# Five edits around the query, attention and expert stages of a two-layer float32 kernel

## What was changed

1. The ring of stored queries has four buffers instead of two, with four semaphores (both layers).
2. Where T is 4 (layer 1), the weights of pieces 2 and 3 and the statistics of group 1 are done before the first product is taken up, and the statistics of group g + 2 after the last product of group g; before, those of g + 1 came behind the first product of g.
3. At the start of an attention pass only the query loads of tile 0 are issued ahead; those of tiles 1 to 3 follow the key copies.
4. In the last attention pass, from the first slot that uses the odd score banks on, TensorE does the transposes of head k - 1 before the values of the group before.
5. In layer 1's expert stage w2's low part is made by VectorE, each one behind w1's.

```diff
+    Q_RING = 4
+    EARLY = T == CG
-        q_out = st.sb("q_out", [P, 2, CG, 2, NQ], F32R)
+        q_out = st.sb("q_out", [P, Q_RING, CG, 2, NQ], F32R)
@@ query stage, SyncE
-                        sp.dma_start(queries[:, bass.ds(g * CG, CG), t], f32(q_out[:, t % 2])).then_inc(q_stored[t % 2], 16)
+                        sp.dma_start(queries[:, bass.ds(g * CG, CG), t], f32(q_out[:, n % Q_RING])).then_inc(q_stored[n % Q_RING], 16)
@@ query stage, VectorE
                 weight_low(1)
+                if EARLY:
+                    weight_low(2)
+                    weight_low(3)
+                    group_stats(1)
...
-                        if n < 2:
+                        if n < 2 and not EARLY:
                             weight_low(2 + n)
-                        if t == 0 and g + 1 < NG:
+                        if t == 0 and g + 1 < NG and not EARLY:
                             group_stats(g + 1)
...
+                        if EARLY and t == T - 1 and g + 2 < NG:
+                            group_stats(g + 2)
@@ query stage, ScalarE
                 weight_high(1)
+                if EARLY:
+                    weight_high(2)
+                    weight_high(3)
+                    root(1)
...
                         if n >= 2:
                             act.wait_ge(q_lo_done, n - 1)
-                            act.wait_ge(q_stored[t % 2], n // 2 * 16)
+                        if n >= Q_RING:
+                            act.wait_ge(q_stored[n % Q_RING], n // Q_RING * 16)
...
+                        if EARLY and t == T - 1 and g + 2 < NG:
+                            root(g + 2)
@@ attention, order of a slot
                 return scores[:-1] + ahead + values + turn + behind + scores[-1:]
+            if last and engine == "pe":
+                return scores + ahead + turn + values + behind
             if engine == "pe":
                 return scores + ahead + values + turn + behind
@@ attention, SyncE
-                for t in range(TT):
-                    load_q(0, t)
+                load_q(0, 0)
                 if split_here:
                     load_ctx(1)
                     keep_parts(0, 0)
...
                     if u[3] and u[0] == "k":
                         move_low(slot_count(-1, u), u)
+                        if u[2] == 1:
+                            load_q(0, u[1] + 1)
@@ ffn_stage, GpSimd
-                w2_low(0, 0)
...
-                        if q < NQD - 1 or ahead(ep, last):
-                            w2_low(e * NQD + q + 1, (ep * NQD + q + 1) % 2)
@@ ffn_stage, VectorE
-                def w1_low(n, par, c):
+                def w_low(n, par, c):
                     dve.wait_ge(w1_hi_d, n * FQ + c + 1)
                     nc.vector.tensor_tensor(w1_lo[:, par, c], w1_raw[:, par, c], f32(w1_hi[:, par, c]),
                                             ALU.subtract).then_inc(w1_lo_d, 1)
+                    dve.wait_ge(w2_hi_d, n * FQ + c + 1)
+                    nc.vector.tensor_tensor(w2_lo[:, par, c], w2_raw[:, par, c], f32(w2_hi[:, par, c]),
+                                            ALU.subtract).then_inc(w2_lo_d, 1)
```

More of the change, by code:

```diff
@@ L195, in query_stage @@
         q_done, q_val_done, q_hi_done, q_lo_done = (st.sem(n) for n in ("q_done", "q_val_done", "q_hi_done", "q_lo_done"))
-        q_stored = [st.sem(f"q_stored{i}") for i in range(2)]
+        q_stored = [st.sem(f"q_stored{i}") for i in range(Q_RING)]
         def piece(p):
@@ L236, in _ @@
                                          first_pass[2].rearrange("(c p) n -> p c n", p=P)).then_inc(raw_in[1], 16)
-                for i in range(2):
-                    sp.wait_ge(q_stored[i], 16 * NG * T // 2)
+                for i in range(Q_RING):
+                    sp.wait_ge(q_stored[i], 16 * NG * T // Q_RING)
                 sp.wait_ge(ctx_in, 16 if split_here else 32)
@@ L295, in _ @@
                         val = q_val[:, t % 2].rearrange("p (b q) -> p b q", b=CG)
-                        nc.vector.tensor_tensor(q_out[:, t % 2, :, 1, :], val, f32(q_out[:, t % 2, :, 0, :]),
+                        nc.vector.tensor_tensor(q_out[:, n % Q_RING, :, 1, :], val, f32(q_out[:, n % Q_RING, :, 0, :]),
                                                 ALU.subtract).then_inc(q_lo_done, 1)
-                        if n < 2:
+                        if n < 2 and not EARLY:
                             weight_low(2 + n)
-                        if t == 0 and g + 1 < NG:
+                        if t == 0 and g + 1 < NG and not EARLY:
                             group_stats(g + 1)
@@ L343, in _ @@
                             act.wait_ge(q_lo_done, n - 1)
-                            act.wait_ge(q_stored[t % 2], n // 2 * 16)
+                        if n >= Q_RING:
+                            act.wait_ge(q_stored[n % Q_RING], n // Q_RING * 16)
                         nc.scalar.activation(q_val[:, t % 2], qp[n % 4][:], ACT.Identity, bias=bias_s[:, t:t + 1],
                                              scale=scale).then_inc(q_val_done, 1)
-                        nc.scalar.activation(q_out[:, t % 2, :, 0, :], qp[n % 4][:, :].rearrange("p (b q) -> p b q", b=CG), ACT.Identity,
+                        nc.scalar.activation(q_out[:, n % Q_RING, :, 0, :], qp[n % 4][:, :].rearrange("p (b q) -> p b q", b=CG), ACT.Identity,
                                              bias=bias_s[:, t:t + 1], scale=scale).then_inc(q_hi_done, 1)
-                        if n < 2:
+                        if n < 2 and not EARLY:
                             weight_high(2 + n)
-                        if t == 0 and g + 1 < NG:
+                        if t == 0 and g + 1 < NG and not EARLY:
                             root(g + 1)
@@ L1549, in gather @@
                         ).then_inc(gathered[par], 16)
[L1551 to L1555, removed]
                 gather(0)
                 gather(1)
-                w2_low(0, 0)
                 def program(e, ep, i, last):
-                    for q in range(NQD):
-                        if q == 0 and e + 2 < E:
-                            gather(e + 2)
-                        if q < NQD - 1 or ahead(ep, last):
-                            w2_low(e * NQD + q + 1, (ep * NQD + q + 1) % 2)
+                    if e + 2 < E:
+                        gather(e + 2)
                     wait_first(pool, scattered, e * (16 * NS), passed)
@@ L1629, in w1_low @@
                                             ALU.subtract).then_inc(w1_lo_d, 1)
+                    dve.wait_ge(w2_hi_d, n * FQ + c + 1)
+                    nc.vector.tensor_tensor(w2_lo[:, par, c], w2_raw[:, par, c], f32(w2_hi[:, par, c]),
+                                            ALU.subtract).then_inc(w2_lo_d, 1)
                 for c in range(FQ):
-                    w1_low(0, 0, c)
+                    w_low(0, 0, c)
                 x_low(0, 0)
@@ L1643, in program @@
                             if q < NQD - 1 or ahead(ep, last):
-                                w1_low(e * NQD + q + 1, (ep * NQD + q + 1) % 2, f)
+                                w_low(e * NQD + q + 1, (ep * NQD + q + 1) % 2, f)
                             if q == NQD // 2 and f == TURN_AT and ahead(ep, last):
```

## The program it belongs to

```python
x = x + L0_xattn(layernorm(x), ctx)   # inner 1024, 16 heads of 64
x = x + L0_ffn(layernorm(x))          # 8 experts of 512 -> 2048 -> 512, each takes its top 400 tokens, exact gelu
x = x + L1_xattn(layernorm(x), ctx)   # inner 512, 16 heads of 32
x = x + L1_ffn(layernorm(x))          # 8 experts of 512 -> 512 -> 512, up to 200 tokens each, relu, gated
# xattn: q = xn Wq + bq; k, v = ctx Wk + bk, ctx Wv + bv; softmax(q k / sqrt(hd)) v Wo + bo
```

## Where the time went without the edit

| | before |
|---|---|
| median of 3 runs | 4095.63 us |
| the profiled execution | 4087.65 us, span 4085.9 us, mean granted clock 0.941 |
| TensorE busy, whole span | 3687.8 us (90%) |
| VectorE / ScalarE / GpSimd busy | 2525.8 / 2020.1 / 261.4 us |
| 60 to 140 us (layer 0 queries) | TensorE busy 57.4 of 80, granted clock 0.85 |
| 2600 to 2700 us (layer 1 queries) | TensorE busy 50.6 of 100, granted clock 0.74 |
| 3955 to 4086 us (layer 1 experts) | TensorE busy 96.6 of 131, VectorE 76.4, ScalarE 54.8, GpSimd 74.1, clock 0.90 |
| 220 to 1540 us (layer 0 attention) | TensorE busy 1313.4 of 1320, clock 1.00 |
| GpSimd `w2_low` (L1554), 32 of them | 1369 ns each, 42.2 us |
| VectorE `w1_low` (L1628), 32 of them | 776 ns each, 24.7 us |
| VectorE `h_lo` of the layer 1 experts (L1641), 32 of them | 1087 ns each, 34.8 us |

### One profiled run, no edit

One profiled execution on the slowest core, in us unless ns is written; L12 is line 12 of the kernel. 1 busy time (PEld: TensorE's weight loads), 2 busy tenths in 40 slices (PEclk: granted clock), 3 DMA queues, 4 the chain that ended last, 5 costly groups with the idle time before them and its releaser, 6 DMA issues. The chain is left out here.

```text
span 4085.9 us, 58963 instructions
## 1 busy us (share of the span) xinstructions
PE 3687.8 (90%) x22074; PEld 3398.7 (83%) x22074; DVE 2525.8 (62%) x5028; ACT 2020.1 (49%) x4025; POOL 261.4 (6%) x215
## 2 busy tenths in 40 slices
PE   6899999999999999893799999579999999998757
PEld 6799999989999999762799999569999999997545
DVE  5377777666666666547444444337777777776555
ACT  3455555555555555411344454236666666655133
POOL 0000000000000000020021121000000000000235
PEclk9899999999999999895899999789999999997768
DMA  5544444444443434132444444332323233221454
GB/s 173 166 140 150 154 143 147 145 132 115 130 117 109 113 109 114 51 104 73 141 124 144 128 126 121 110 117 87 99 69 98 72 96 98 68 71 28 111 156 124
DMA packets 275604, 467.06 MB, mean 114 GB/s; under 512 B 49105, under 2 KB 185425, under 8 KB 263033
## 3 DMA queue, kind: packets, MB, share of 16 engines
q1 hardware_dynamic: 262264, 443.43, 35.4%
q0 software_dynamic: 13056, 19.86, 2.7%
HBM read 290.35 MB, written 101.76 MB: 96 GB/s over the span
## 5 line engine op out<-in xcount | busy, mean ns | idle before, releaser
L68 PE MATMUL a_up<-c_hi,weights 128*128 128x362 f32 (+1 forms) x3072 | 861.6, 335 | 19.0 <-DVE a_k_low L914 19.0
L856 ACT ACTIVATE a_probs<-a_sc,a_neg_max 100x722 f32<-100x722 f32 x501 | 432.7, 864 | 679.2 <-DVE a_neg_max L940 679.0
L68 PE MATMUL a_up<-weights,c_hi 128*121 128x512 f32 x2304 | 725.0, 396 | 0.0
L68 PEld LDWEIGHTS a_up<-c_hi,weights 128*128 128x128 f32 x3072 | 558.8, 190 | 20.5 <-DVE a_k_low L914 19.9
L68 PE MATMUL a_up<-c_lo,weights 128*128 128x362 f32 (+1 forms) x1536 | 505.2, 329 | 0.0
L68 PEld LDWEIGHTS a_up<-weights,c_hi 128*121 128x121 f32 x2304 | 423.0, 184 | 90.4
L68 PE MATMUL a_up<-weights,c_lo 128*121 128x512 f32 x1152 | 475.6, 413 | 13.7 <-PEq L108 12.0
L940 DVE TENSOR_REDUCE a_neg_max<-a_sc 100x1 f32<-100x722 f32 x501 | 452.5, 903 | 47.3 <-PE a_sc L784 47.0
L840 ACT ACTIVATE a_kx<-a_up,a_bk 128x362 fp32r<-128x362 f32 (+1 forms) x768 | 387.2, 560 | 147.4 <-PE a_up L68 147.1
L947 DVE TENSOR_TENSOR a_pt<-a_tp,a_pt 121x600 fp32r<-121x600 f32 x512 | 397.8, 777 | 59.7 <-ACT a_pt L862 51.0
L792 PE MATMUL a_tp<-ident,a_probs 100*121 100x100 f32 x3072 | 413.8, 272 | 13.6 <-DVE a_probs L932 13.6
(11 more groups left out here) (273 smaller groups left out, 6249.7 us busy)
## 6 DMA issues: line engine op xcount, KB each, us to landing
f_w_raw<-in_L_w SPq DMA_DIRECT2D x80, 1024.0 KB
c_hi<-ctx_parts SPq DMA_DIRECT2D x32, 1452.0 KB, 6.9
c_lo<-ctx_parts SPq DMA_DIRECT2D x32, 1452.0 KB, 11.7
a_q_in<-queries SPq DMA_DIRECT2D x512, 50.0 KB, 2.2
c_raw<-in_ctx_t SPq DMA_DIRECT2D x16, 1452.0 KB, 6.8
ctx_parts<-c_hi SPq DMA_DIRECT2D x16, 1452.0 KB, 5.0
ctx_parts<-c_lo SPq DMA_DIRECT2D x16, 1452.0 KB, 8.8
a_kx<-a_k_low SPq DMA_DIRECT2D x256, 90.5 KB, 2.2
```

The source lines that it names most:

```text
L68: last = nc.tensor.matmul(out, w, m, start=(first and n == 0), stop=(final and n == len(todo) - 1))
L856: nc.scalar.activation(probs[:, k % 2, 0:NK].rearrange("p (a n) -> p a n", a=2), scores_at(k, last)[0:NQ, :, 0:KH], ACT.Exp, bias=neg_max[ ...
```

## On the chip

Run time went down by 2.4%.

The changed kernel takes 3997.13 us, the median of four runs (3991.54 to 4003.13), against 4094.7 us of the kernel before (four runs, 4093.28 to 4099.96). The ratio is 0.9755 with a 95% interval of 0.9744 to 0.9767: 97.6 us saved, more than twice the 43 us that were forecast.

The account below looks back on a forecast made before the run. TensorE was taken as full over most of the span, with gains only where it waits; the terms summed to 47 us (4049 us), taken as 4053 us for overlaps or the weights' DMA, range 4033 to 4075.

Parts of the forecast that it names:

- Experts of layer 1: Layer 1's expert stage: w2 differences moved from GpSimd to VectorE end most of TensorE's 21.2 us wait for h_lo; 18 us.
- Queries of layer 1: Layer 1's query stage: statistics start about one product earlier, leaving 2 to 3 us of each 6.9 us wait; 12 us gained.
- Ring of four: Stored queries: ScalarE's 21.0 us mostly go, TensorE sees part of its 15.9 us wait for xt_lo; 8 us.
- Query loads behind key copies: Start of attention passes: copies cost TensorE 6.9 us, the context's transfers stay ahead; about 4 us over both layers.
- Last values behind transposes: Last attention passes: values fill part of the 9.6 us wait for scaled probabilities, next scores come later; 5 us, both layers.
- The way to the other side: TensorE's waits only change cause, VectorE's added 22 us land on the path, nothing else gained: 4117 us; slower given 0.01.

## Looking back

### Why the direction was right and the size too small

**The main cause of the outcome.** TensorE's waits shrank in five places, each where its edit acts, and three of the five were forecast at 17 to 38% of their size. By the profiles the ring of four gave 21.1 us (forecast 8), the order of loads and copies 23.8 us (9.8 and 14.0; forecast 4), the transposes ahead of the last values 18.9 us (11.1 and 7.8; forecast 5), the earlier statistics 14.1 us (forecast 12) and w2 on VectorE 16.5 us (forecast 18); stretches without an edit changed by 2.2 us in all, the other way. Built in alone, the first three saved 20.1, 14.5 and 17.5 us by the medians. The last two were not run alone. That the statistics made the layer 1 queries shorter rests on the ring alone having left them at 98.0 us, and the experts' saving on no other edit acting there; in the two kernels that have both edits these stretches take 83.1 and 83.7 us and 116.9 and 117.7 us, in the six without them 97.8 to 101.0 and 133.5 to 137.3 us. The forecast was 47 us as a sum, less 4 us for overlaps that the stretches do not show. It came to 4053 us with a range of 4033 to 4075; 3997.13 us lies 36 us below that range.

**Experts of layer 1: held.** The forecast was 18 us, because GpSimd's run of four differences holds up VectorE's h_lo (the low part of the experts' hidden values) and with it TensorE. Measured: 16.5 us. (The time of "some 15" us an expert was too low: the forecast's own window, 131 us for eight, gives 16.4, and the changed kernel takes 14.7.) TensorE's wait for h_lo fell from 21.2 to 1.6 us and h_lo itself from 1087 to 369 ns; a gather that TensorE now reaches too early costs 7.5 us. VectorE's busy time in the stretch even fell, from 77.8 to 70.0 us, although it took over 22 us of work, for its h_lo fell from 34.8 to 11.7 us.

**Queries of layer 1: held.** The forecast let the earlier statistics leave 2 to 3 us of each of three waits of 6.9 us for scaled rows, and counted 12 us. The waits went to 2.6 us each and the stretch gave 14.1 us.

**Ring of four: mis-sized.** The forecast was 8 us, half of the 15.9 us that TensorE waited for transposed rows from 60 us on. The whole stage, from 0 us, had 25.1 us of these waits, and they fell to 7.5 us, 17.6 us less; TensorE's busy time fell by another 2.7 us as the clock rose from 0.90 to 0.97. ScalarE waited 28.3 us for stores before and 2.4 us after. The wait was counted in too narrow a window, and then halved with no row for it. The releaser named was VectorE's low part, which comes behind ScalarE's high part, which stood behind the wait for the store. With the ring alone the kernel took 4074.25 against 4094.32 us.

**Query loads behind key copies: the step that failed most.** The forecast was 4 us over both layers, because the context's transfers would still be ahead of the copies. They are, but they themselves stood behind the loads in the same queue, and the time of issuing the loads was put at nothing. SyncE's queue in layer 1 before:

```profile
2703.64 15.33 SPq L655 DMA_DIRECT2D a_q_in<-queries  x32
2719.01 0.42 SPq L648 DMA_DIRECT2D c_hi<-ctx_parts  x1
2719.47 0.43 SPq L649 DMA_DIRECT2D c_lo<-ctx_parts  x1
```

and after:

```profile
2649.78 3.59 SPq L672 DMA_DIRECT2D a_q_in<-queries  x8
2653.42 0.42 SPq L665 DMA_DIRECT2D c_hi<-ctx_parts  x1
2653.89 0.43 SPq L666 DMA_DIRECT2D c_lo<-ctx_parts  x1
2654.83 5.66 SPq L682 DMA_DIRECT2D a_kx<-a_k_low  x8
```

Issuing 32 small loads takes the queue 15.33 us, 0.48 us each (16 in layer 0, of twice the bytes, take 10.12 us, 0.63 us each). VectorE, which needs the copies gone before it can write a third low key, is released 13.6 us after the context's first load is issued before (2732.59) and 13.3 us after it in the changed kernel (2666.69):

```profile
2732.59 1.09 DVE L914 SCALAR_TENSOR_TENSOR a_k_low<-a_up,a_bk,a_kx 128x362 fp32r<-128x362 f32 x2 [16.78 <-DMA a_kx<-a_k_low]
```

```profile
2666.69 1.09 DVE L932 SCALAR_TENSOR_TENSOR a_k_low<-a_up,a_bk,a_kx 128x362 fp32r<-128x362 f32 x2 [4.67 <-DMA a_kx<-a_k_low]
```

So the time ran from the issue of context and copies, and the change moved that issue forward by the issue time of 24 loads. With the same loads issued by ScalarE's queue instead, SyncE issued layer 0's context load 4.2 us after the clearing instead of 11.7, and VectorE was released 16.6 us behind that load, 15.9 before. The loads' bytes were still there; only their issue had left the queue. (That kernel took 4087.19 us, because ScalarE then spent 7.75 and 11.50 us on issuing.) The sum had also taken TensorE's wait of 6.9 us in layer 0 as the whole; layer 1 had one of 12.1 us, in a stretch that had not been looked at. Both went, and TensorE's busy time in the two stretches fell by another 4.8 us, at a clock of 0.95 where it was 0.85 and 0.81. With this edit alone the kernel took 4079.85 against 4094.32 us.

**Last values behind transposes: mis-sized by more than a factor of three.** The forecast was 5 us over both layers: the values would fill a part of the 9.6 us for which TensorE waited for scaled probabilities. That wait was not what the order cost. The chain of one head in layer 0's last pass before:

```profile
1702.53 1.42 PE L792 MATMUL a_tp<-ident,a_probs 100*121 100x100 f32 x6
...
1703.98 0.67 ACT L862 ACTIVATE a_pt<-a_tp 121x600 fp32r<-121x600 f32 x1 [3.90 <-PE a_tp L792]
...
1704.69 0.78 DVE L947 TENSOR_TENSOR a_pt<-a_tp,a_pt 121x600 fp32r<-121x600 f32 x1 [2.74 <-ACT a_pt L862]
...
1705.58 0.60 DVE L932 TENSOR_SCALAR a_probs<-a_probs,a_row_inv 100x722 f32<-100x722 f32 x1
...
1706.37 0.31 DVE L982 SCALAR_TENSOR_TENSOR a_o_t<-a_pv,a_bv,a_pv_rest 64x100 f32<-64x100 f32 x1
...
1706.83 1.57 PE L819 MATMUL a_pv<-a_pt,a_v 121*128 121x200 f32 x6 [1.68 <-DVE a_o_t L982]
1708.20 1.42 PE L792 MATMUL a_tp<-ident,a_probs 100*121 100x100 f32 x6
```

The probabilities were scaled at 1706.18, the transposes began at 1708.20: 2.0 us a head, in which the values first waited for VectorE's sum and then ran. After:

```profile
1678.82 0.60 DVE L950 TENSOR_SCALAR a_probs<-a_probs,a_row_inv 100x722 f32<-100x722 f32 x1
...
1679.47 0.88 PE L810 MATMUL a_tp<-ident,a_probs 100*121 100x100 f32 x6 [0.85 <-DVE a_probs L950]
...
1680.12 0.89 PE L837 MATMUL a_pv<-a_pt,a_v 121*128 121x200 f32 x6
```

The transposes follow 0.05 us behind the scaling, and from head to head it takes 3.2 to 4.6 us instead of 5.0 to 5.7 (the last head, with no values in front, took 3.7 before too). Both passes also ran at a clock of 0.64 and 0.65, which the forecast never priced, and rose to 0.75. With this edit alone the kernel took 4076.82 against 4094.32 us. Making the sum earlier and leaving the values in front did not help: that kernel took 4101.97 against 4095.69 us, and needed 5.0 and 5.1 us from head to head even before its scaling ran into GpSimd's work. So what pays is to take the values out of the transposes' way; how the 2.0 us divide between their own time and their wait for the sum stays open.

**The way to the other side** (VectorE's added 22 us on the path, 4117 us) did not come about: in layer 1's experts VectorE was busy for 70.0 of 117.7 us with the added work in it, and TensorE's wait for its h_lo was 1.6 us.

### What to carry to other kernels

A wait's total in a window is worth only as much as the window: list the waits of every stretch in which an edit acts, and follow a named releaser back until the first one that waited for something else. Count DMA issues as work of the queue that issues them: a burst of small loads at a stage's start costs every later transfer of that queue its issue time, so put first what somebody waits for. On an in-order engine an instruction that nobody waits for soon should not stand in front of the one that closes the chain.

### What the hardware showed that was not expected

- A burst of small loads was issued at 0.48 us each (25 KB) and 0.63 us each (50 KB) by SyncE; ScalarE's queue took 0.65 us each for 12 of the latter (7.75 us).
- A VectorE scaling with one input in SBUF took 2.62 us instead of 0.60 beside one GpSimd difference of 2.36 us. The Trainium skill ("SBUF — State Buffer", "Who interferes with whom") counts such scalings among the instructions that can take the shared pair; this case's trace bears it out.
- VectorE's `h_lo` of 0.37 us stood still for up to 4.78 us. Six of the 32 took 2.78 to 4.78 us in the kernel before, and each of them ended 0.23 or 0.24 us behind the last of three or four GpSimd instructions in a row, not between two of them.
